# Two layers of window attention: the K product a step ahead, two buffers for the rounded input, TensorE's instruction stream aligned

**Profiler page.** How to read it: one execution, slowest core, us unless ns; L and a number is a source line. 1 busy time by engine, 2 the same in 40 slices (tenths; PEclk the granted TensorE clock), 3 DMA queues, 4 the chain that set the end, 5 groups by cost and what they waited for, 6 DMA issues and landing times.

```text
span 730.3 us, 36596 instructions; the slowest of 8 cores (725.4 to 730.3 us)
## 1 busy us (share of the span) xinstructions
PE 698.4 (96%) x15440; PEld 609.4 (83%) x15440; DVE 652.4 (89%) x1352; ACT 647.6 (89%) x1442; POOL 574.0 (79%) x642
## 2 busy tenths in 40 slices
PE   5699999999999999999999999999999999999996
PEld 4588788888888888888888888878888888888883
DVE  4689899999989999999899999979899999999995
ACT  1498899999989999999899999979999999999994
POOL 2487698788877888888788888868898897889771
PEclk9899999999999999999999999999999999999997
DMA  8310120110110111111011111000000000001111
GB/s 220 108 29 3 38 70 3 50 48 26 54 49 24 50 48 42 38 48 48 27 52 49 37 38 53 26 15 24 19 22 25 27 14 25 26 31 41 40 45 46
DMA packets 22314, 30.59 MB, mean 42 GB/s; under 512 B 4823, under 2 KB 21000, under 8 KB 22152
## 3 DMA queue, kind: packets, MB, share of 16 engines
q1 hardware_dynamic: 21032, 27.85, 12.5%
q10 hardware_dynamic: 1120, 0.40, 0.2%
HBM read 15.36 MB, written 12.85 MB: 39 GB/s over the span
## 4 chain that ended last, share of the span: by engine, by line
PE 87%; issue 4%; ACT 3%; DMA 2%; DVE 2%; POOL 1%; ACTq 1%; SPq 0%; POOLq 0%
PE low_banks L779 15%; PE low_banks L805 14%; PE low_banks L791 13%; PE o_banks L821 12%; PE q_bank L833 11%; PE q_bank L767 6%; PE q_bank L770 3%; PE q_bank L768 3%; PE k_bank L770 3%; PE k_bank L768 3%; PE k_bank L767 3%; DMA ident<-in_ident 1%; POOL probs L471 1%; DMA xr<-in_x 1%; ACT probs L513 1%
## 5 line engine op out<-in xcount | busy, mean ns | idle before, releaser
L471 POOL TENSOR_TENSOR probs<-probs,inv_sums 128x392 f32<-128x392 f32 x256 | 213.5, 852 | 116.9 <-DVE inv_sums L711 113.3
L703 DVE TENSOR_REDUCE sums<-probs 128x8 f32<-128x392 f32 x256 | 138.2, 540 | 19.7 <-ACT probs L513 18.9
L513 ACT ACTIVATE probs<-logits 128x392 f32<-128x392 f32 x256 | 140.8, 550 | 0.6 <-DVE logits L672 0.6
L672 DVE TENSOR_TENSOR logits<-low_banks,neg_max 128x392 f32<-128x392 f32 x256 | 132.8, 560 | 4.4
L791 PE MATMUL low_banks<-ident,probs 113*113 113x113 f32 x1024 | 129.7, 267 | 4.1 <-POOL probs L471 2.7
L791 PEld LDWEIGHTS low_banks<-ident,probs 113*113 113x113 f32 x1024 | 124.1, 179 | 9.3 <-POOL probs L471 4.9
L461 POOL TENSOR_TENSOR xn_lo<-xn,xn_hi 128x392 fp32r<-128x392 f32 x128 | 121.1, 946 | 12.5 <-ACT xn_hi L546 12.5
L664 DVE TENSOR_REDUCE neg_max<-low_banks 128x16 f32<-128x784 f32 x128 | 124.7, 974 | 4.5
L521 ACT COPY probs_t<-low_banks 128x392 f32<-128x392 f32 x256 | 122.6, 479 | 3.8 <-PE low_banks L791 3.7
L779 PE MATMUL low_banks<-k_pair,q_t 64*49 64x98 f32 x4096 | 116.9, 248 | 6.9 <-issue 4.6
L344 POOL TENSOR_SCALAR xn<-x1r,cur_mean_B,cur_rstd_B 128x392 f32<-128x392 f32 x64 | 109.2, 1707 | 1.3 <-issue 1.3
(11 more groups left out here) (95 smaller groups left out, 1209.8 us busy)
## 6 DMA issues: line engine op xcount, KB each, us to landing
out<-y_t SPq DMA_DIRECT2D x64, 196.0 KB, 2.9
xr<-in_x SPq DMA_DIRECT2D x56, 206.5 KB, 3.5
xr<-in_x SPq DMA_DIRECT2D x8, 295.0 KB, 3.0
bias_tab<-in_bias_rev SPq DMA_DIRECT2D x49, 0.8 KB
mask_tab<-in_mask SPq DMA_DIRECT2D x1, 392.0 KB, 8.6
w_qkv_B<-in_qkv_w_B SPq DMA_DIRECT2D x1, 192.0 KB, 7.6
w_qkv_A<-in_qkv_w_A ACTq DMA_DIRECT2D x1, 192.0 KB, 6.1
group_avg<-in_group ACTq DMA_DIRECT2D x1, 64.0 KB, 3.5
```

The source lines that it names most:

```text
L471: nc.gpsimd.tensor_tensor(heads, heads, inv, ALU.mult).then_inc(probs_done, 1)
L513: nc.scalar.activation(heads_of(st, half).rearrange("p h j k -> p j h k")[:, :, :, 0:N], logits[:, half], ACT.Exp).then_inc(exp_done, 1)
L672: nc.vector.tensor_tensor(logits[:, half], pair_scores(half).rearrange("p (j h k) -> p j h k", h=2, k=N), top, ALU.add).then_inc(shifted, 1)
L703: nc.vector.tensor_reduce(sums[:, 2 * half:2 * half + 2, :].rearrange("p h j -> p (h j)"), heads_of(st, half).rearrange("p h j k -> p (h j ...
```

**Old kernel.**

- time, median of 3 runs: 736.89 us (730.2 to 795.62)
- profiled execution: time, span: 732.14 us, 730.3 us
- TensorE matmuls, weight loads: 698.4 us busy (96%), 609.4 us (83%), x15440 each
- VectorE, ScalarE, GpSimd busy: 652.4 us (89%), 647.6 us (89%), 574.0 us (79%)
- granted TensorE clock by core: 0.980 to 0.994
- chain that ended last, by engine: PE 87%, issue 4%, ACT 3%, DMA 2%, DVE 2%, POOL 1%
- instruction queues: q8: 123 packets, 2.02 MB; q14: 39 packets, 0.32 MB

**Computes.**

```python
def layer0(x):   # shifted windows, mask; scale 128 ** -0.5
    xw = window_partition(roll(groupnorm(x, G=32), (-3, -3)))    # (windows, 49, 128)
    q, k, v = split_heads(xw @ qkv_w + qkv_b)                     # 4 heads of 32
    attn = softmax(q @ k.T * SCALE + mask)
    return roll(window_reverse(attn @ v @ proj_w + proj_b), (3, 3))
def layer1(x):   # plain windows, relative bias; scale 32 ** -0.5
    ...
    attn = softmax(q @ k.T * SCALE + rel_bias)
    ...
x = x + layer0(x)
x = x + layer1(x)                # x: (64, 56, 56, 128) float32
```

**Patch.** TensorE's turn of the loop was Q, K, transposes, output product, V, attention, scores. It becomes Q, transposes, output product, V, attention, K of the step after the next (`after`), scores. `xn_hi` and `xn_lo` get two buffers each. ScalarE's turn now begins with the outputs of `before`, the rounding and one half of the K copy, which waits for the scores of the step before (there is one `k_pair`). GpSimd normalises the probabilities of `prev` at the start of its turn instead of those of `cur` at its end, and the difference comes before the normalisation of the input. VectorE does the first sums and their reciprocals, and the second sums, before the statistics. At the start of its stream, before the transposes and before V, `addr_align` pads TensorE's instruction stream so that what follows stands at slot 115, 136 and 160 of a block of 256.

```diff
+FETCH_BLOCK = 256
+PE_SLOT_START, PE_SLOT_T, PE_SLOT_V = 115, 136, 160
...
-        xn_hi = sb("xn_hi", [128, TOK], F32R)
-        xn_lo = sb("xn_lo", [128, TOK], F32R)
+        xn_hi = [sb(f"xn_hi{i}", [128, TOK], F32R) for i in range(2)]
+        xn_lo = [sb(f"xn_lo{i}", [128, TOK], F32R) for i in range(2)]
...
@@ GpSimd, step
+                if prev is not None:
+                    normalise_probs(prev, 0)
+                    normalise_probs(prev, 1)
+                if after is not None:
+                    low_part(after)
                 if later is not None and later.n > 1:
                     normalise(nc.gpsimd, pool, later)
-                if after is not None:
-                    low_part(after)
-                if cur is not None:
-                    normalise_probs(cur, 0)
-                    normalise_probs(cur, 1)
...
@@ ScalarE
             def copy_keys(st, odd):
                 at_least(act, k_done, st.n + 1)
+                at_least(act, scores_done, st.n)
...
             def high_part(st):
                 at_least(act, norm_done, st.n + 1)
-                at_least(act, k_done, st.n)
+                at_least(act, q_done, st.n - 1)
...
             def step(u, before, prev, cur, nxt, after, later):
+                if before is not None:
+                    take_outputs(before, 1)
+                    take_outputs(before, 0)
+                if after is not None:
+                    high_part(after)
                 if nxt is not None:
...
+                    copy_keys(nxt, 0)
                     copy_queries(nxt)
-                if after is not None:
-                    high_part(after)
...
                     exponentials(cur, 0)
-                if nxt is not None:
-                    copy_keys(nxt, 0)
-                if cur is not None:
                     exponentials(cur, 1)
                 at_phase(cur, (MEAN, VAR), stat_copy(act), order="BA")
-                if prev is not None:
-                    take_outputs(prev, 0)
                 if nxt is not None:
                     copy_values(nxt)
-                if prev is not None:
-                    take_outputs(prev, 1)
...
@@ VectorE, step
-                if cur is not None:
-                    sum_probs(cur, 0)
-                earlier = step_at(u - 3)
-                if earlier is not None and earlier.stream == "A":
-                    x1_stats(earlier)
...
+                if cur is not None:
+                    sum_probs(cur, 0)
+                    invert_sums(cur, 0)
+                    sum_probs(cur, 1)
+                earlier = step_at(u - 3)
+                if earlier is not None and earlier.stream == "A":
+                    x1_stats(earlier)
                 if cur is not None and cur.stream == "A" and cur.strip + STAT_LEAD < TOTAL:
                     chunk_stats(cur.strip + STAT_LEAD)
                 if cur is not None:
-                    invert_sums(cur, 0)
-                    sum_probs(cur, 1)
                     invert_sums(cur, 1)
...
@@ TensorE
+            nc.tensor.addr_align(FETCH_BLOCK, offset=PE_SLOT_START)
             pe.wait_ge(group_loaded, 16)
...
             def step(u, before, prev, cur, nxt, after, later):
                 if nxt is not None:
...
                     project(nxt, q_bank, 0).then_inc(q_done, 1)
-                    project(nxt, k_bank, 1).then_inc(k_done, 1)
+                    if before is not None:
+                        nc.tensor.addr_align(FETCH_BLOCK, offset=PE_SLOT_T)
...
                 if before is not None:
                     project_outputs(before, nxt)
+                    if nxt is not None:
+                        nc.tensor.addr_align(FETCH_BLOCK, offset=PE_SLOT_V)
...
                 if prev is not None:
                     attend(prev)
+                if after is not None:
+                    if after.stream == "B" and after.strip == 0:
+                        pe.wait_ge(weights_ready["B"], 1)
+                    at_least(pe, hi_done, after.n + 1)
+                    at_least(pe, k_copied, 2 * after.n)
+                    project(after, k_bank, 1).then_inc(k_done, 1)
                 if nxt is not None:
                     at_least(pe, shifted, 2 * nxt.n)
```

More of the change, by code:

```diff
@@ L461, in low_part @@
                 nc.gpsimd.tensor_tensor(
-                    xn_lo[:, :].rearrange("p (w q) -> p w q", q=N), windows_of(xn[st.n % 3]),
-                    xn_hi[:, :].bitcast(F32).rearrange("p (w q) -> p w q", q=N), ALU.subtract).then_inc(lo_done, 1)
+                    xn_lo[st.n % 2][:, :].rearrange("p (w q) -> p w q", q=N), windows_of(xn[st.n % 3]),
+                    xn_hi[st.n % 2][:, :].bitcast(F32).rearrange("p (w q) -> p w q", q=N), ALU.subtract).then_inc(lo_done, 1)
             def normalise_probs(st, half):
@@ L544, in high_part @@
                 at_least(act, norm_done, st.n + 1)
-                at_least(act, k_done, st.n)
-                nc.scalar.copy(xn_hi[:, :].rearrange("p (w q) -> p w q", q=N), windows_of(xn[st.n % 3]))\
+                at_least(act, q_done, st.n - 1)
+                nc.scalar.copy(xn_hi[st.n % 2][:, :].rearrange("p (w q) -> p w q", q=N), windows_of(xn[st.n % 3]))\
                     .then_inc(hi_done, 1)
@@ L766, in project @@
                 cols = slice(part * CH, (part + 1) * CH)
-                nc.tensor.matmul(bank[:, 0:TOK], w_high[:, cols], xn_hi[:, :], start=True, stop=False)
-                nc.tensor.matmul(bank[:, 0:TOK], w_low[:, cols], xn_hi[:, :], start=False, stop=False)
+                nc.tensor.matmul(bank[:, 0:TOK], w_high[:, cols], xn_hi[st.n % 2][:, :], start=True, stop=False)
+                nc.tensor.matmul(bank[:, 0:TOK], w_low[:, cols], xn_hi[st.n % 2][:, :], start=False, stop=False)
                 at_least(pe, lo_done, st.n + 1)
-                return nc.tensor.matmul(bank[:, 0:TOK], w_high[:, cols], xn_lo[:, :], start=False, stop=True)
+                return nc.tensor.matmul(bank[:, 0:TOK], w_high[:, cols], xn_lo[st.n % 2][:, :], start=False, stop=True)
             def scores():
@@ L837, in step @@
                 if nxt is not None:
-                    if nxt.stream == "B" and nxt.strip == 0:
-                        pe.wait_ge(weights_ready["B"], 1)
                     at_least(pe, hi_done, nxt.n + 1)
```

**Estimate beforehand.** TensorE, busy 96% of the span, was taken as the bound. From 737 us, 18 came off for uneven pace and 13 went on for tile-shape switches, giving 732; 3 less at the first and last steps gave 729, range 712 to 744.

**After the run.** Change in run time: +2.1%.

The changed kernel takes 748.85 us (median of 4 runs, 748.12 to 749.45); the kernel before, on the same chip, 734.84 us. The ratio is 1.0212, 95% interval 1.0152 to 1.0272: slower by 2.1%.

A forecast was written before the change was run, and what follows sets the result against it.

The forecast's parts named there:

- late steps: TensorE steps at 5.49 us in one stretch against 5.25 in another; most of 15 to 20 us should go, 18 counted.
- the first and last steps: Steps where one stream runs alone; waits that vanish there might bring 3 us more.
- a change of tile shape in each step: K after small attention tiles pays 0.2 us, scores return about half: 0.1 us x 127, about 13 us added.
- the alignment: Padding of TensorE's instruction stream: removes no more than issue gaps ahead of scores, 5 to 8 us, inside the 18.
- GpSimd's wait for the inverted sums: GpSimd's late normalisation of the probabilities, waiting 113 us for these sums, named as causing some of the 15 to 20 us.
- The slower outcome that I named: Full 0.2 us per K product (25 us), only 8 us returned: 754 us; slower by over 2% had chance 0.14.

**Why the prediction was wrong.**

729 us was forecast, with a range to 744; it took 748.85. The forecast took 18 us off for late steps that would go and 3 for the first and last steps, and put 13 on for a change of tile shape in each step, 0.1 us. A step is the time from one Q product to the next; there are 128, and the usual step is the most frequent one.

**Main cause.** Moving the K product between attention and scores costs 26.5 us: the changed kernel takes 748.85 us, and with K put back behind Q (and with it ScalarE's half copy of K back between the exponentials), all else kept, 722.34. It does so in two ways. A full-array product between two products on small tiles adds a change of tile shape: K's first matmul holds TensorE for 0.37 us instead of 0.18, and put behind V, also full-array, it takes 0.18 again. And taking K from between Q and the transposes uncovers ScalarE: V needs the copy of the transposed probabilities, which stands behind the copy of Q, and the output product ahead of V holds 0.81 us instead of 0.67. With the copy of Q cut to half it was 0.67 again. The two make 0.34 us between the usual steps (5.52 and 5.19), but 0.25 between the mean ones (5.56 and 5.31), since with K behind Q about half of the steps have the transposes wait for GpSimd's normalised probabilities (about 0.92 us instead of 0.79).

**The switch was mis-sized.** I saw it and counted 0.2 us for K, but gave half of it back to the scores, on the ground that they would now follow a full-array product. They do not get it back: they take 0.83 us behind K, and 0.83 behind attention in the kernel with K moved up behind V. The term was 13 us and should have been 0.2 x 126 = 25. The Trainium skill says in TensorEngine Tiling (Array Packing), Key Properties, that changing the tiling mode, and not just the tile, drains TensorE. The traces agree: 0.37 against 0.18 us where the shape changes ahead of K, and 0.38 against 0.18 at Q behind the scores in both kernels.

**The wait of V was put at nothing.** I read only what the new place of K would collide with, not what its old place had covered: 0.53 us of work between Q and the transposes. The wait is 0.14 us per step, 18 us over 126. About 0.07 came back in many steps, since scores no longer wait for the second half of the K copy (0.90 us before, 0.83 after). Together 0.20 + 0.14 - 0.07 = 0.27; the usual step went from 5.26 to 5.52. Over 126 steps the measured 0.26 is 33 us.

**The gain from the late steps was near in size, in part wrong in cause.** The profiled spans differ by 746.3 - 730.3 = 16 us, so some 17 of the 33 us came back, against 21 forecast. About half of these are gaps of up to 2.4 us that wait for no other engine, most of them inside the scores and the rest in Q's products behind them: on the slowest core of the kernel before, six steps with such a gap, or with the clock low behind one, are together 9.0 us longer than usual ones. What the other 8 us come from was not taken apart; some lie in the first and last steps. I allowed the alignment 5 to 8 us; with K behind Q it is worth all of the 12, 734.15 us without and 722.34 with it. The new orders and buffers, without alignment and with K in its old place, leave the time unchanged (ratio 1.0006, 0.9986 to 1.0026). GpSimd's wait for the inverted sums, to which I gave a part, did not shrink (113 us before, 125 after). In the changed kernel the alignment is idle (749.54 us without it, 748.85 with it), because with K's few long matmuls between attention and scores the gaps there are gone already: they were gone, too, when K alone was moved in the kernel before, unaligned (792.08 us, since V and K then wait longer for ScalarE). So the change pays 26.5 us for what the alignment gives for nothing.

**The slower outcome that I named**, 754 us if the switch costs the full 0.2 us and only 8 us return, had the switch right; the time came near it by another sum, with V's wait on top and a larger return.

Not settled: the gaps are put down to the supply of instructions because only the layout of the stream was changed when they went; no record shows a fetch that came late. That they sit in the stream itself fits their times, which are near each other on all cores: in the kernel before, the gaps over 1.2 us in the chains of the eight cores fall at 70 to 75 us, 202 to 219, 352 to 355 and 477 to 484. Why K's place ends them without alignment stays open. The instruction queue moved 123 packets, 2.02 MB, before and 128, 2.10 MB, after, about 16.4 KB each. The Trainium skill, Runtime: NRT & Kernel Launch, Instruction fetch mechanics, has blocks of 16 KiB or 256 instructions, which agrees, and calls the cost of crossing a boundary mostly hidden. If the gaps are such crossings, most were hidden here too, and the others came in the dense stretch or right behind it, 1.46 us for one.

**What to carry to other kernels.**

On a saturated TensorE, count the changes of tile shape per step before a product is moved, and keep full-array products side by side: each extra change cost 0.2 us here, with nothing back from the product behind it. Ask of every product that is moved what its old place was hiding, and follow the engine whose copy the next product waits for. If a trace shows rare gaps without a releaser in a dense run of small matmuls, try the layout of the instruction stream alone before reordering the work.

**What the runs showed of the hardware that was not expected.**

- A gap in TensorE's stream that waits for nothing the profile shows can cost twice. Without alignment and with K behind Q: 1.72 us of no matmuls, and then a mean granted clock of 0.57 over 4 us, in which eight transposes took 1.50 us instead of 0.79. Another, of 1.46 us in the kernel before, left the clock at its upper level, and its step took 6.98 us instead of 5.26. Over all eight cores, between 40 and 700 us, the clock fell 14 times in these two kernels together, each time within 0.7 us of the end of a gap of 1.4 to 2.4 us; in the other six kernels, with no such gap, it never fell there. Gaps of up to 1.8 us also passed without a fall.
- Alignment of one engine's stream alone, with no product or wait changed, moved the time from 734.15 to 722.34 us with K behind Q and hardly at all with K between attention and scores (749.54 and 748.85).
- The gaps hit the cores unequally: without alignment, with K behind Q, the eight spans ran from 721.6 to 735.5 us, and with it from 716.7 to 719.9. The slowest core sets the time.
